# Two attentions with one product for keys and queries, 64 own keys, and values taken through the output weights first

**Profiler page.** One profiled execution on the slowest core, in us unless ns is written; L12 is line 12 of the kernel. 1 busy time (PEld: TensorE's weight loads), 2 busy tenths in 40 slices (PEclk: granted clock), 3 DMA queues, 4 the chain that ended last, 5 costly groups with the idle time before them and its releaser, 6 DMA issues. The chain is left out here.

```text
span 510.7 us, 18373 instructions
## 1 busy us (share of the span) xinstructions
PE 408.8 (80%) x7878; PEld 326.3 (64%) x7878; DVE 319.0 (62%) x885; ACT 294.9 (58%) x604; POOL 189.9 (37%) x257
## 2 busy tenths in 40 slices
PE   1787877875998777797877778688977679999995
PEld 1465664464998767754767667576756447777664
DVE  2579887326767766763535556647876668777632
ACT  3396778454568777595333434458876456665430
POOL 2748631496003444121001213254465055333343
PEclk9989799995999999999899999989999989999998
DMA  7931000000002234102000000020100000000100
GB/s 212 219 96 42 22 1 2 0 2 1 4 4 61 75 93 97 27 1 83 3 4 5 4 4 5 4 58 23 44 22 1 2 0 22 22 21 22 41 23 21
DMA packets 21649, 17.79 MB, mean 35 GB/s; under 512 B 1888, under 2 KB 18656, under 8 KB 21312
## 3 DMA queue, kind: packets, MB, share of 16 engines
q1 hardware_dynamic: 21568, 16.62, 12.5%
HBM read 14.51 MB, written 2.10 MB: 33 GB/s over the span
## 5 line engine op out<-in xcount | busy, mean ns | idle before, releaser
L545 ACT ACTIVATE region_a<-banks 128x1024 f32<-128x1024 f32 (+2 forms) x41 | 35.9, 888 | 40.0 <-PE banks L1375 21.5
L519 POOL TENSOR_TENSOR region_a<-region_h 128x512 f32<-128x512 f32 x32 | 40.0, 1268 | 47.6 <-DVE region_h L1097 47.4
L499 POOL COPY region_r<-region_x 32x256 f32<-32x256 f32 x64 | 25.3, 396 | 62.0 <-PE banks L1295 59.0
L528 POOL TENSOR_TENSOR x_res<-x_res,w_att 128x128 f32<-128x128 f32 x32 | 14.0, 459 | 86.1 <-DVE w_att L1015 86.1
L1007 DVE COPY region_t<-banks 64x1024 f32<-64x1024 f32 x16 | 19.6, 1228 | 34.6 <-PE banks L1427 33.3
L545 ACT ACTIVATE region_h<-banks 128x512 f32<-128x512 f32 (+2 forms) x40 | 29.5, 772 | 18.4 <-PE banks L1513 9.2
L1375 PE MATMUL banks<-shared,region_r 128*64 128x128 bf16 x1024 | 33.8, 221 | 7.0 <-issue 5.5
L1295 PE MATMUL banks<-region_h,region_r 64*64 64x64 f32 x1024 | 37.8, 217 | 1.8 <-issue 1.8
L545 ACT ACTIVATE region_t<-banks 64x1024 f32<-64x1024 f32 x16 | 16.3, 1018 | 38.9 <-PE banks L1427 35.9
L1313 PE MATMUL banks<-region_r,region_a 64*64 64x64 f32 x1024 | 28.8, 226 | 11.6 <-issue 11.3
L1375 PEld LDWEIGHTS banks<-shared,region_r 128*64 128x64 bf16 x1024 | 29.8, 111 | 10.0 <-issue 6.6
(11 more groups left out here) (192 smaller groups left out, 1099.5 us busy)
## 6 DMA issues: line engine op xcount, KB each, us to landing
x_res<-in_x SPq DMA_DIRECT2D x8, 256.0 KB, 8.1
region_h<-in_ctx SPq DMA_DIRECT2D x8, 256.0 KB, 3.6
region_a<-in_w_down_router SPq DMA_DIRECT2D x16, 128.0 KB, 3.1
region_t<-in_ctx SPq DMA_DIRECT2D x8, 256.0 KB, 3.0
out_x<-x_res SPq DMA_DIRECT2D x8, 256.0 KB, 2.3
region_h<-in_b_up SPq DMA_DIRECT2D x2, 512.0 KB, 9.0
region_h<-in_a_up SPq DMA_DIRECT2D x2, 512.0 KB, 11.8
region_t<-in_a_down SPq DMA_DIRECT2D x8, 128.0 KB, 3.2
```

What stands on the lines that cost most here:

```text
L499: pool.tensor_copy(dst, src).then_inc(xbd_pool, 1)
L519: pool.tensor_tensor(h_s(k)[:, part], h1_s[:, part], h2_s[:, part], ALU.add).then_inc(ff["h"], 1)
L545: return act.activation(dst, src, ACT.Copy)
```

**Starting point.**

- median of 3 runs: 511.34 us
- the profiled execution: 512.48 us, span 510.7 us
- busy: PE, DVE, ACT, POOL: 408.8, 319.0, 294.9, 189.9 us
- mean granted TensorE clock: 0.965 of full speed
- k products (L1203) of attention 0: start 17.9 to 76.7 us
- k products (L1203) of attention 1: start 341.0 to 388.6 us

**Computes.**

```python
def _L0_xattn_ref(q, k, v, Wq, bq, Wk, bk, Wv, bv, Wff, bff):   # one head
    qp, kp, vp = q @ Wq.T + bq, k @ Wk.T + bk, v @ Wv.T + bv
    scores = einsum('bhqd,bhkd->bhqk', qp, kp) / sqrt(D)         # causal mask
    out = einsum('bhqk,bhkd->bhqd', softmax(scores), vp)
    return out @ Wff.T + bff
# _L1_xattn_ref: the same with no mask and no Wff
x = x + tanh(g_xattn[0]) * _L0_xattn_ref(_layernorm(x), ctx, ctx, ...)
x = x + tanh(g_ffn[0])   * _L0_ffn_ref(_layernorm(x), ...)       # 64 Kronecker experts, top 2, up and down
x = x + tanh(g_xattn[1]) * _L1_xattn_ref(_layernorm(x), ctx, ctx, ...)
x = x + tanh(g_ffn[1])   * _L1_ffn_ref(_layernorm(x), ...)       # 4 LoRA experts, top 2
```

**Change tried.**

- Scores are `lnT` times `z`, with `z` = (Wk-side times Wq-side product) applied to ctx, plus a vector `g`. The product of the two weights is formed on the chip, once, in steps 0 and 1 of attention 0 for both layers; query and key biases are folded into it (the normalised rows are made as (x - mean)/std + 1, so that the ones carry the bias).
- Scores are taken for the 64 own keys of each query only: 128x256 per chunk. The causal mask of layer 0 enters as a product of the identity and a bf16 mask before the scores.
- The maximum is subtracted by VectorE from the scores; one exponential covers the chunk; VectorE sums the rows.
- ctx goes through the output weights first (`v`), with the output bias added on VectorE; one 64-row product of probabilities and `v` gives what is added to `x_res`. The `u` product and copy, and GpSimd's bias add on `x_res`, are gone.
- The copy of the transposed normalised rows moves from VectorE to ScalarE. The ctx buffer is free once it is transposed.

```diff
@@ ScalarE, attention_step
+                    act.wait_ge(S["lnT_pe"], k + 1)
+                    if k >= 2:
+                        act.wait_ge(S["s_pe"], k - 1)
+                    copy(lnT_s(L, k), banks[:, 1, :]).then_inc(S["lnT"], 1)
...
-                    for i in range(CHUNK):
-                        j2 = (k % 2) * CHUNK + i
-                        ins = act.activation(prob_s(L, k)[:, i * D:(i + 1) * D], sm_s(L, k)[:, i * D:(i + 1) * D],
-                                             ACT.Exp, bias=negm[:, j2:j2 + 1], scale=SCALE,
-                                             accum_out=rsum[:, j2:j2 + 1])
-                    ins.then_inc(S["prob"], 1)
+                    act.activation(prob_s(L, k), sm_s(L, k), ACT.Exp, scale=SCALE).then_inc(S["prob"], 1)
...
-                    act.activation(kT_s(L, k), banks[:, 2, :], ACT.Identity, bias=bk[L]).then_inc(S["k"], 1)
-                    if L == 1:
-                        q_out(L, k, act)
+                    act.activation(z_s(L, k), banks[:, 2, :], ACT.Identity, bias=g_col[:, L:L + 1]).then_inc(S["z"], 1)
@@ VectorE, attention_step
-                    dve.tensor_tensor(sm_s(L, k).rearrange("p (t m) -> p t m", t=CHUNK),
-                                      banks[:, 4, :].rearrange("p (t m) -> p t m", t=CHUNK),
-                                      spread(masks[L], 1, CHUNK), ALU.add).then_inc(S["s_ev"], 1)
...
-                    dve.tensor_scalar(negm[:, CHUNK * (k % 2):CHUNK * (k % 2 + 1)], mx[:, :], -SCALE, None,
-                                      ALU.mult).then_inc(S["sm"], 1)
...
-                    dve.tensor_copy(lnT_s(L, k), banks[:, 1, :]).then_inc(S["lnT"], 1)
...
-                    dve.tensor_copy(uT_s(L, k), banks[:, 6, :]).then_inc(S["u"], 1)
...
+                    link(dve.tensor_reduce(mx[:, :], scores, AX_X, ALU.max))
...
+                    dve.tensor_tensor(sm_s(L, k).rearrange("p (t m) -> p t m", t=CHUNK), scores,
+                                      spread(mx[:, :], 2, KEYS), ALU.subtract).then_inc(S["sm"], 1)
...
+                    link(dve.tensor_copy(w_nat, banks[:, 6, :].rearrange("p (l w d) -> p l w d", l=2, w=2)))
+                    link(dve.tensor_reduce(wq_sum, w_nat[:, :, 0, :], AX_X, ALU.add))
+                    dve.tensor_tensor(v_col, bq2, wq_sum, ALU.subtract).then_inc(w_ready, 1)
+                if L == 0 and j == 1:
+
+                    dve.wait_ge(wg_pe, 1)
+                    link(dve.tensor_scalar(a_col, banks[:, 7, 256:258], 1.0 / D, None, ALU.mult))
+                    for layer in range(2):
+                        dve.tensor_scalar(w_g[layer], banks[:, 7, layer * 128:(layer + 1) * 128],
+                                          a_col[:, layer:layer + 1], None, ALU.add)
+                    link(dve.tensor_scalar(g_mean, banks[:, 7, 260:262], 1.0 / D, None, ALU.mult))
+                    dve.tensor_tensor(g_col, g_mean, banks[:, 7, 258:260], ALU.add).then_inc(wg_ready, 1)
...
+                    dve.tensor_reduce(rsum[:, 0:CHUNK], prob_s(L, k).rearrange("p (t m) -> p t m", t=CHUNK),
+                                      AX_X, ALU.add).then_inc(S["sum"], 1)
...
+                k = j - 1
+                if here(k):
+                    dve.wait_ge(S["v_pe"], k + 1)
...
+                    dve.tensor_tensor(v_s(L, k).rearrange("p (c d) -> p c d", d=D),
+                                      banks[:, 3, :].rearrange("p (c d) -> p c d", d=D),
+                                      spread(bias_x[:, L * 128:(L + 1) * 128], 1, CHUNK), ALU.add).then_inc(S["v"], 1)
@@ TensorE, attention_step
-                    tiles4(lambda c: pe.matmul(banks[:, 4, c], qT_s(L, k)[:, c], kT_s(L, k)[:, c],
-                                               start=True, stop=True)).then_inc(S["s_pe"], 1)
+                    if L == 0:
...
+                        pe.matmul(banks[:, 4, 0:KW].rearrange("p (t m) -> p t m", t=CHUNK), ident_b[:, :],
+                                  spread(mask_b[:, :], 1, CHUNK), start=True, stop=True)
+                    for t in range(CHUNK):
+                        for b in range(2):
+                            own = slice(t * D + 64 * b, t * D + 64 * b + 64)
+                            ins = pe.matmul(banks[64 * b:64 * b + 64, 4, t * KEYS:(t + 1) * KEYS], lnT_s(L, k)[:, own],
+                                            z_s(L, k)[:, own], start=(L == 1), stop=True, skip_group_check=True)
...
-                    transpose4(5, prob_s(L, k)).then_inc(S["pt_pe"], 1)
+                    for u in range(2):
+                        ins = pe.transpose(banks[:, 5, u * 128:(u + 1) * 128], prob_s(L, k)[:, u * 128:(u + 1) * 128], ident)
...
+                if L == 0 and j == 1:
+
+                    pe.wait_ge(w_ready, 1)
+                    for layer in range(2):
...
+                        pe.matmul(banks[:, 7, layer * 128:(layer + 1) * 128], k_nat, q_nat, start=True, stop=True)
...
-                    tiles4(lambda c: pe.matmul(banks[:, 6, c], ctx_ring(L, k)[:, c], pT_s(L, k)[:, c],
-                                               start=True, stop=True)).then_inc(S["u_pe"], 1)
...
+                    for u in range(2):
+                        for tau in range(2):
+                            for b in range(2):
+                                rows64, c = slice(64 * tau, 64 * tau + 64), (b * 2 + u) * D
+                                ins = pe.matmul(banks[64 * b:64 * b + 64, 6 + tau, u * D:(u + 1) * D],
+                                                pT_s(L, k)[rows64, u * 128 + 64 * b:u * 128 + 64 * b + 64],
+                                                v_s(L, k)[rows64, c:c + D], start=True, stop=True)
+                    ins.then_inc(S["o_pe"], 1)
...
-                    pe.matmul(banks[:, 2, :], wk[L], ctxT_s(L, k), start=True, stop=True).then_inc(S["k_pe"], 1)
...
-                    pe.matmul(banks[:, 3, :], wq[L], lnT_s(L, k), start=True, stop=True).then_inc(S["q_pe"], 1)
...
+                    pe.matmul(banks[:, 2, :], w_g[L], ctxT_s(L, k), start=True, stop=True).then_inc(S["z_pe"], 1)
...
+                    for u in range(2):
+                        for b in range(2):
+                            for tau in range(2):
+                                at, c = (2 * u + tau) * D + 64 * b, (b * 2 + u) * D
+                                ins = pe.matmul(banks[64 * tau:64 * tau + 64, 3, c:c + D], ctxT_s(L, k)[:, at:at + 64],
+                                                wout[L], start=True, stop=True)
+                    ins.then_inc(S["v_pe"], 1)
...
-                    tiles4(lambda c: pe.matmul(banks[:, 7, c], uT_s(L, k)[:, c], wout[L],
-                                               start=True, stop=True)).then_inc(S["o_pe"], 1)
```

More of the change, by code:

```diff
@@ L32 @@
 CHUNKS = TILES // CHUNK
+KEYS = 64
+KW = CHUNK * KEYS
 EPS = 1e-5
@@ L89, in flamingo_kernel @@
         power = sb("power", 2 * CHUNK)
-        negm = sb("negm", 2 * CHUNK)
+        wcol = sb("wcol", 12)
+        mask_b = sb("mask_b", 64, BF16)
         rsum = sb("rsum", 2 * CHUNK)
@@ L101, in flamingo_kernel @@
         ident = const[:, 0:128]
-        masks = [const[:, 128:256], const[:, 256:384]]
+        causal = const[:, 128:256]
         iota = const[:, 384:448]
@@ L112, in flamingo_kernel @@
         y_r = lambda t: w_att[:, (t % 4) * 128:(t % 4) * 128 + 128]
-        bq = [col_c[:, 0:1], col_c[:, 3:4]]
+        bq2 = col_c[:, 0:4:3]
         bk = [col_c[:, 1:2], col_c[:, 4:5]]
+        w_g = wq
+        wq_sum, v_col, a_col, g_mean, g_col = (wcol[:, 2 * i:2 * i + 2] for i in range(5))
         bv0 = col_c[:, 2:3]
@@ L130, in flamingo_kernel @@
         lnT_s = lambda L, k: att_buf(L, 2, k)
[L131 to L136, removed]
+        z_s = lambda L, k: att_buf(L, 3, k)
+        v_s = lambda L, k: att_buf(L, 4, k)
+        sm_s = lambda L, k: att_buf(L, 5, k)[:, 0:KW]
+        prob_s = lambda L, k: att_buf(L, 6, k)[:, 0:KW]
+        pT_s = lambda L, k: att_buf(L, 7, k)[:, 0:KW]
+        w_nat = A[:, 8192:8704].rearrange("p (l w d) -> p l w d", l=2, w=2)
         vff_tmp = A[:, 9216:9472]
@@ L214, in flamingo_kernel @@
         ctx_in_sem = [sem(f"ctx_in_{i}") for i in range(4)]
-        names = ("stats ln xb ctxT_pe lnT_pe ctxT lnT k_pe q_pe k q s_pe s_ev sm prob pt_pe pt u_pe u "
-                 "o_pe x").split()
+        names = "stats ln ctxT_pe lnT_pe ctxT lnT z_pe z v_pe v s_pe sm prob sum pt_pe pt o_pe x".split()
         att = [{n: sem(f"att{L}_{n}") for n in names} for L in range(2)]
@@ L301, in inverse_std @@
             link(eng.tensor_tensor(half, m[:, :, 0], y, ALU.mult))
-            link(eng.tensor_scalar(half, half, -1.0, None, ALU.mult))
+            link(eng.tensor_scalar(half, half, -1.0, lift, ALU.mult, ALU.add))
             eng.nop().then_inc(done, 1)
[L305 to L314, removed]
         def down_one_hot(copy, x):
@@ L452, in attention_step @@
                     pair_chain(j // 2 + 1, S, before)
[L453 to L461, removed]
                 k = j - 3
```

(77 more changed lines are left out.)

39 lines of the change are left out of this document (24 added, 15 removed).

**After the run.** The edit saved 3.5% of the run time.

The changed kernel takes 493.23 us (median of 4 runs, 491.69 to 497.62) against 511.99 us before: ratio 0.965, 95% interval 0.958 to 0.972, so 18.8 us faster. A second set of runs on another chip gave 0.969 (0.962 to 0.977). The profiled execution took 497.62 us, the longest of the four, with a span of 495.8 us; the profiled pair therefore differs by 14.9 us in span, less than the medians do.

What follows compares the result with a forecast made beforehand. Both attentions were taken as pipelines with all engines nearly full, so all must get lighter. Gains of 10 us, 10 us and 6 us minus 3 us of preparation sum to 23 us, so 488 us, range 477 to 501 us.

Steps and rivals of the forecast that it cites:

- Chunk period of attention 0: Attention 0, chunk period of 8.4 us: 1.4 us less per chunk, 10 us over seven, before 3 us for weight preparation.
- Attention 1: Second attention, products running from 341.0 to 388.6 us: gains about as much as attention 0, 10 us.
- Drains: End of each attention, chain from scores to x: some 4 us shorter each, counted as 6 us of both together.
- Engine terms: Per chunk and layer in both attentions: PE saves 1.9 us, ACT about 1.5 us, DVE about 2.3 us; POOL loses the bias add.
- Preparation: New serial weight preparation ahead of the first z in attention 0: costs 3 us.
- The rival: Attention's 64-row matmuls don't overlap: v and output 2.3 us each, PE up 1 us per chunk, 520 us; chance of slower 0.04.

Runs made afterwards that it cites:

- the second trace: The changed kernel run again with no edit, beside the other kernels on the same chip: 497.53 us, against 514.73 us for the kernel before.

**Why the prediction was right, and which of its terms were wrong.**

The main cause: the attentions themselves got some 31 to 35 us shorter, and 17 to 19 us of gain came out, since the new weight preparation and an accident of code placement took most of the rest. By the traces, from the first key product to the first expert product in layer 0, and from the first key product to the first output product of the last feed-forward in layer 1, the kernel before needed 215.0 us and the changed one 183.5 and 179.8 us. The largest part is the joint product: with keys and queries as two products again the same stretches took 199.7 us. Without preparing anything, the kernel with the joint product ran in 485.45 us and the one with two products in 503.26 us, 17.8 us apart. The 64 own keys are the second part: 7 to 12 us of these stretches, 6 to 8 us of run time. Of the 15 us of these stretches between before and the two-product kernel, what the own keys leave is shared by the single exponential, the values taken first, and the freed copies and bias add; no run separated them.

- **Chunk period of attention 0, predicted 1.4 us less (10 us in all).** Right: 58.8 us became 48.7 us over seven periods, 1.44 us each.
- **Attention 1, predicted 10 us.** Right in size: 47.6 us became 36.0 us, 11.6 us.
- **Drains, predicted 6 us of both.** Too small: 76.9 us became 70.7 us and 31.7 us became 28.1 us, 9.8 us (13.8 us in the second trace).
- **Engine terms, predicted 1.9 us of PE work less per chunk.** Too large. In the windows from first to last key product PE was busy for 47.4 us before and 38.0 us after in attention 0, 41.3 and 33.6 us in attention 1. These windows hold seven periods, so that is 1.3 and 1.1 us a chunk. The period fell by 1.4 and 1.7 us: TensorE's time without work fell too, from 6.3 to 2.4 us in attention 1 (11.4 to 10.7 us in attention 0), as the other engines got lighter beside it. VectorE lost 2.1 and 0.7 us a period (2.3 predicted), ScalarE 0.8 and 1.4 us (1.5 predicted). So a period 1.4 us shorter came out of terms that were not all right.
- **Preparation, predicted 3 us.** This term failed. The 3 us had no sum behind them, and the preparation is a chain: transposes, copy, row sum, products, five VectorE operations, and only then the first product that everything waits for. The first product came at 27.4 us instead of 17.9 us, and a kernel without the preparation was 12.1 us faster, about 7 us of it from the start and the rest mainly from the placement below. Part of the chain's length is contention: GpSimd's memsets, which used to come after its bias add, now start at 18.1 us beside the chain, and VectorE operations of 0.28 us took 1.5 to 1.9 us. Two of them ended 0.08 us after a memset had ended, the others were queued behind them. With the memsets held back they took 0.28 us again and the first product came 1.9 us sooner. The Trainium skill, "SBUF — State Buffer", section "Who interferes with whom", says that `copy` and `tensor_scalar` can contend with GpSimd for a shared port pair; this trace agrees for `tensor_scalar`, which was held until the memset ended, while a row sum beside a later memset took 0.42 us; the copy was queued behind a held operation, so it shows nothing by itself.
- **Unchanged stages, left out of the sum.** This was the other miss. The down-expert stage has the same source and took 95.1 us before and 101.4 and 105.5 us after. TensorE stops by itself, for up to 1.5 us, after every 127 or so matmul records, each time behind a 16 KB transfer of instructions, and the changed number of matmuls ahead moved these stops into groups on which ScalarE and VectorE wait. With 72 small matmuls added at the front, in time in which TensorE was idle, the stage took 94.2 us and the kernel 488.2 us. With scores 128 keys wide again the stage took 95.1 us; 48 matmuls added to that version brought it to 102.4 us and the kernel from 496.8 to 502.6 us.
- **The rival, that the 64-row products don't overlap (2.3 us each).** It did not happen: 1.26 us for the values and 0.79 us for the output. Its 520 us does not follow from its own terms either: 1 us in each of 14 periods and 5 us of preparation on 511 us are 530 us, or 524 us with the shorter drains.

The forecast of 488 us was 5 us short of 493.2 us. By the first trace its gains were 5 us too small (31.5 us against 26 us) and its costs 13 us too small (9.5 us at the start, 6.3 us of placement and 0.8 us elsewhere, against 3 us). That the total came so near is in part luck: the two misses have opposite signs, and the profiled execution was 4 us longer than the median.

**What to carry to other kernels.**

Precomputing a product of weights pays per chunk and costs once: count its cost as a chain up to the first product that needs it, and look at what the other engines start doing beside it. When a change alters the number of TensorE instructions, read the unchanged stages of both traces too, and compare versions where the stops of TensorE fall in the same places; a part of a change can look worthless, as the 64 own keys did here (497.5 us with them, 496.8 us without), because its gain is paid back in another stage. Where such stops are long, a few matmuls ahead, in time in which TensorE is idle, are a cheap knob: 72 of them brought 488.2 us, 0.952 of the time before, against 0.969 without them.

**What the runs showed of the hardware.**

- In a stage of small matmuls TensorE stops for 0.2 to 1.9 us (1.5 us in the changed kernel's first trace) about every 127 matmul records (254 records with the weight loads). The stops follow the count of instructions in the program, not the time: in three traces with the same TensorE program they stood at matmul records 700, 827, 1082, 1208 and 1336 from the first gather, and with 72 more matmuls ahead at 502, 629, 756, 884 and 1265.
- All 144 such stops in that stage, in ten traces, ended 1.2 to 1.6 us after a 16 KB transfer of the instruction queue had ended. Their lengths vary between executions: in the expert-up stage of three traces with the same TensorE program they came to 9.6, 12.3 and 13.9 us, and that stage, unchanged too, took 88.0, 92.6 and 92.2 us.
- The Trainium skill, "Runtime: NRT & Kernel Launch", section "Instruction fetch mechanics", says that instructions are refilled in blocks of 256 and that crossing a block boundary is mostly hidden. The spacing and the transfers agree with such blocks. That the crossing is mostly hidden does not hold in this stage, where the stops came to 8.8 to 10.2 us in the fast placement and 13.6 to 14.8 us in the traces of the changed kernel's TensorE program, plus what the waiting engines lose. What sets the length of a single stop was not shown.
- Nops written at the front of TensorE's program left the instruction count of the profile at 18,891 and the stops where they were; 72 matmuls at the front moved them. Whether the nops were in the program that ran was not shown.
- VectorE `tensor_scalar` operations of 0.28 us on SBUF took up to 1.90 us beside a GpSimd memset of 1.8 us: they ended 0.08 us after it. One that reads PSUM took 0.35 us beside it, as without it, and a row sum 0.42 us.
- The mean granted TensorE clock was 0.965 in the kernel before and 0.940 in the changed one. From the last key product of attention 0 to the first expert-up product it was 0.93 before and 0.83 after, with TensorE busy for 63.0 of 76.9 us and 59.2 of 70.7 us. What this costs was not measured.
